# Eight expert weight blocks, not nine, are copied to bf16 in device memory

### What is the reference?

```python
x = layernorm(x + attn(x))          # linear attention, elu(q)+1, elu(k)+1
h = x @ down_w + down_b             # 2048 -> 1024
gate = softmax(top2(softmax(x @ router_w + router_b - cost)))
for k in (0, 1):                    # two experts for each row
    out += gate_k * (gelu(gelu(h) @ w1[e_k] + b1) @ w2[e_k] + b2)
out += 0.1 * (gelu(gelu(h) @ shared_w1 + b) @ shared_w2 + b)
out = out @ up_w + up_b + gelu(x) @ core_w + core_b
x = layernorm(x + out)
# hidden sizes of the experts: 1024, 2048, 3072, 4096, 1024, 2048, 3072, 4096
```

### Which lines change?

Group 11's w2 block leaves the list of copied blocks. The four pieces then hold 4, 1, 2 and 1 blocks where they held 4, 1, 2 and 2, so that the first three pieces are as large as before and each piece begins one group later. `wb` is one block smaller, and the ring reads group 11's w2 as float32 from `wts`, like the blocks ahead of it.

```diff
-CAST = [EX0 + 2 * g + 1 for g in range(11, 20)]
-CAST_PARTS = [CAST[0:4], CAST[4:5], CAST[5:7], CAST[7:9]]
+CAST = [EX0 + 2 * g + 1 for g in range(12, 20)]
+CAST_PARTS = [CAST[0:4], CAST[4:5], CAST[5:7], CAST[7:8]]
```

### What does the profiler show before the change?

The page is one execution under the profiler, slowest core; times in us unless marked ns, Lnnn a source line. Parts: engine busy times, 40 slices in busy tenths (PEclk is TensorE's granted clock), DMA queues, the critical chain, the costliest instruction groups (busy, mean ns, idle before and its releaser), DMA issues.

```text
span 1151.3 us, 19463 instructions; the slowest of 8 cores (1126.9 to 1151.3 us)
## 1 busy us (share of the span) xinstructions
PE 1041.4 (90%) x7106; PEld 583.1 (51%) x7106; DVE 425.8 (37%) x677; ACT 279.3 (24%) x488; POOL 232.7 (20%) x328
## 2 busy tenths in 40 slices
PE   5899999999999999874989989998899998887995
PEld 2344443333434444433667766664566776653442
DVE  0333333645667983200542221221212121122567
ACT  0110133442222344231642111111011111112235
POOL 8000230102001121520112221211122222225000
PEclk9899999999999999896999999999999999998998
DMA  9999999999999999999899999999999999998925
GB/s 143 171 178 163 150 187 129 143 126 154 171 134 161 203 158 111 143 231 179 125 166 187 167 169 193 172 202 212 206 235 233 199 196 230 229 231 272 179 96 197
DMA packets 99285, 205.28 MB, mean 178 GB/s; under 512 B 7601, under 2 KB 12465, under 8 KB 99186
## 3 DMA queue, kind: packets, MB, share of 16 engines
q0 software_dynamic: 78400, 165.70, 87.7%
q1 hardware_dynamic: 20786, 38.25, 10.9%
HBM read 310.61 MB, written 46.40 MB: 310 GB/s over the span
## 4 chain that ended last, share of the span: by engine, by line
PE 67%; DMA 22%; issue 4%; DVE 3%; POOL 2%; ACT 1%; another core or an unknown queue 0%; DVEq 0%; ACTq 0%; SPq 0%; POOLq 0%
PE bk L155 65%; DMA rE<-wts 9%; DMA xg<-rC,slt 3%; DMA rC<-wts 2%; DMA ms<-x 2%; DMA rA<-x 2%; DMA rS<-wts 2%; DVE rA L163 1%; PE bk L849 1%; POOL xg L1822 1%; DMA ms<-xg 1%; DVE ms L163 0%; DVE rA L1472 0%; ACT ms L159 0%; ACT rC L159 0%
## 5 line engine op out<-in xcount | busy, mean ns | idle before, releaser
L159 ACT ACTIVATE rC<-bk,sml 128x192 bf16<-128x192 f32 (+3 forms) x160 | 76.8, 481 | 388.4 <-PE bk L155 385.2
L155 PE MATMUL bk<-rC 128*128 128x512 bf16 (+5 forms) x928 | 153.6, 324 | 4.3 <-DMA rC<-wts 2.8
L155 PE MATMUL bk<-rD,rB 128*128 128x128 bf16 x2048 | 120.5, 220 | 5.3 <-DMA rD<-wts 3.0
L155 PEld LDWEIGHTS bk<-rD,rB 128*128 128x128 bf16 x2048 | 117.2, 99 | 11.1 <-issue 9.8
L155 PEld LDWEIGHTS bk<-rC 128*128 128x128 bf16 (+1 forms) x928 | 88.6, 100 | 63.2 <-issue 11.6
L163 DVE TENSOR_TENSOR rA<-rA,bk 128x512 f32<-128x512 f32 x64 | 43.7, 683 | 168.6 <-PE bk L155 168.6
L155 PE MATMUL bk<-rE,rC 128*128 128x512 bf16 (+1 forms) x424 | 95.5, 379 | 8.6 <-DMA rE<-wts 5.2
L155 PE MATMUL bk<-rC,rE 128*128 128x192 bf16 (+3 forms) x608 | 82.6, 293 | 6.0 <-DMA rE<-wts 6.0
L155 PE MATMUL bk<-rD,rA 128*128 128x512 bf16 x256 | 64.2, 404 | 16.7 <-DMA rA<-x 16.7
L155 PEld LDWEIGHTS bk<-rE,rC 128*128 128x128 bf16 (+1 forms) x424 | 41.2, 99 | 58.9 <-issue 14.1
L155 PEld LDWEIGHTS bk<-rC,rE 128*128 128x128 bf16 x608 | 55.6, 98 | 30.0 <-issue 7.6
(11 more groups left out here) (153 smaller groups left out, 1265.8 us busy)
## 6 DMA issues: line engine op xcount, KB each, us to landing
rE<-wts POOLq DMA_DIRECT2D x62, 512.0 KB
rC<-wts POOLq DMA_DIRECT2D x58, 512.0 KB, 20.0
wb<-wts POOLq DMA_DIRECT2D x36, 512.0 KB
rD<-wts POOLq DMA_DIRECT2D x32, 512.0 KB, 27.8
rS<-wts POOLq DMA_DIRECT2D x30, 512.0 KB, 65.0
rA<-x POOLq DMA_DIRECT2D x16, 512.0 KB, 47.6
yd<-ms SPq DMA_DIRECT2D x16, 512.0 KB, 9.0
out<-rA SPq DMA_DIRECT2D x32, 256.0 KB, 2.4
```

Source lines behind the costliest of these rows:

```text
L155: return e.matmul(o, lt, r, start=a, stop=z, skip_group_check=skip)
L159: return e.activation(o, i, f, **kw)
```

### What were the times without the change?

| What | Value |
|---|---|
| median of 3 runs | 1159.41 us (1158.73 to 1162.0) |
| time of the profiled execution | 1152.96 us |
| its span, slowest core (core 7) | 1151.3 us |
| TensorE busy | 1041.4 us, 90% of the span |
| bytes moved by DMA | 205.28 MB, mean 178 GB/s |
| read from and written to HBM | 310.61 MB and 46.40 MB |
| chain that ended last | PE 67%, DMA 22%, issue 4%, DVE 3% |

### What happened to the run time?

Change in run time: -1.4%.

The kernel with eight copied blocks took 1141.1 us (median of 5 runs) where nine took 1159.41 us. The ratio is 0.9859, 95% interval 0.9821 to 0.9896, which is 16.3 us less (12 to 21). In a second set of runs, beside the first experiments, the ratio was 0.9892 (0.9831 to 0.9953), 12.5 us less. The medians are over all runs, but runs in which one die was held at a lower clock are left out of the ratios and of the means over spans; they were most of the runs of the fourth experiment, which is therefore compared on the other die.

What follows compares the result with a forecast made beforehand. The prediction took the DMA engines to bound the kernel where the change acts. 14.8 us saved less 4 given back made about 10.8, counted as 9 for ring waits: 1150.5 us, with 8 chances in 10 for 1144 to 1159.

Steps and rivals of the forecast that it cites:

- the sum: Whole kernel: 14.8 us of DMA time saved less 4 given back, about 10.8 us, counted as 9.
- the DMA time of a copied block: DMA queue ahead of the scatters: one block fewer frees about 14.8 us, shrinking TensorE's gap from 20 to some 6.
- the float32 load: Around 800 to 850 us: group 11's second matrix read as float32 gives back about 4 us, some hidden behind TensorE.
- the ring: Loads in the ring also wait for places that TensorE frees, so 10.8 us of gain is counted as 9.
- The way to a slower kernel that the forecast named: Before group 11 the ring eats the earlier start, float32 load fully on path: about 4 us later, 1163.5; slower: 0.10.

Runs made afterwards that it cites:

- the first experiments: The first four follow-up runs, on one shared chip, where the nine-block kernel took 1156.26 us; the unchanged eight-block kernel, run again there, took 1142.43 us.
- the fourth experiment: Against the eight-block kernel, the ring read group 12's bf16 copy in place of group 11's second matrix; median 1146.63 us.
- the repeated run: The eight-block kernel run again with nothing changed, beside other follow-up kernels on one chip; 1142.43 us (median of 4), ratio 0.9892 to nine blocks.

### Why was the prediction right in kind and too small?

The main cause of the gain is the one forecast: TensorE no longer stands still before the first expert. That gap was 19.6 us on the mean of the eight cores and is 1.2 us with eight blocks, since the scatters of the expert rows find less in the DMA queue ahead of them: the first rows are read back 21.3 us earlier. Two runs bound it. With the ninth block copied behind the scatters the gap closed as well, yet the kernel took 1165.6 us against 1156.3 with all nine ahead of them: the work came back as waits for the ring's loads. With seven blocks the gap had nothing left to give, and the slowest core's span was 1151.1 us against 1141.3 with eight. So eight gains because it takes DMA work away altogether, and just as much as fits into the gap.

What failed is one term of the sum, the DMA time of a copied block. The forecast took 14.8 us: 2.10 MB written at 142 GB/s, the mean of the stretch from 400 to 450 us. With ten blocks against eight on one chip (eight by leaving a block out of the third piece in place of the last, which took 0.9847 of the time of nine and so gained as much), the first scattered rows came 40.4 us later, 20.2 us for a block. The gap was thus forecast to keep 6 us, and kept 1.2. With 20.2 in the place of 14.8 the forecast's own sum gives 16 us less 1 or 2, against the measured 16.3 and, in the second set of runs, 12.5. That it comes so near is in part luck, as the losses behind the gap were put too low as well: at 4 us for the float32 load and 1.8 for the ring, where the mean lead (how much earlier TensorE reaches a point, on the mean of the eight cores) fell from 17.4 us at the first expert to 9.0 at the combining, and from 18.8 to 11.3 in the repeated run.

The 142 GB/s were wrong in two ways. They count what is written (the page before has 205.28 MB moved where 310.61 MB were read), and a copy within device memory reads 4.19 MB and writes 2.10, all of it on the same memory; and they are a mean over loads into SBUF, which are quicker (178 to 183 GB/s where they are float32 and no copies run), and copies, which are slower (110 to 121 GB/s with ten blocks). The page before has the better price: 310.61 MB read and 46.40 MB written, 310 GB/s over a span in nearly all of which the DMA engines are busy, and 6.29 MB at that rate are 20.3 us. The Trainium skill's HBM Reference (section Specifications) gives each of two streaming cores an effective 358 GB/s; an estimate from that figure is 17.6 us for a block. The measured 20.2 us lies nearer to that than to the forecast's 14.8. That memory bandwidth, and not the DMA engines' handling of both sides, is the limit was not shown.

The term against it was right: a float32 load of group 11's matrix was put at some 4 us. From the sixth expert to the seventh, the stretch that holds group 11, TensorE took 58.8 us with nine blocks and 63.1 with eight, and 58.2 with eight and that matrix read from a bf16 copy. It is no constant, though: with group 12's matrix read as float32 too (seven blocks), the way from the seventh expert to the eighth took 79.7 us against 70.8, 8.9 us more, with waits for loads that stand behind that matrix in the queue.

One effect was left out of the sum, and it adds: after the gap the first product of the first expert ran at a lower clock, 64 matmuls in 7.45 us, and without it in 5.44, with a granted clock in 500 to 550 us of 1.00 after against 0.76 before; the mean lead grows from 17.4 to 19.5 us by the second expert. Another was given 1.8 us and takes more: the ring's and the core weights' loads limit TensorE again from about 670 us on (a wait of 5.5 us there on the mean of the cores, 3.1 before), and the lead falls to 16.7 us by the fourth expert. The way to a slower kernel that the forecast named was the ring eating up the earlier start, with the float32 load on the path in full; the first half of it happened in full only when the ninth block was kept and moved behind the scatters.

Between the combining and the end another few us of the mean lead were lost in the traces (9.0 us at 1033 us, 5.0 at the end of the cores, 11.3 and 8.5 in the repeated run). In that last stretch, on the mean of the cores, TensorE stood idle for 2.7 us before and 5.0 and 4.2 after, and its mean granted clock was 0.94 before and 0.92 after in both; what caused that is open.

### What carries over to other kernels?

Work that is put ahead "for free" is free only up to the next transfer that somebody waits for in the same queue. Look at the DMA share just before it. Here it was about 1 with nine and ten copied blocks, and each block delayed the awaited transfer by 20 us or more; with eight it was 0.81 to 0.99 in 450 to 480 us, and taking out one more brought the first expert only 1.3 us forward. Price a copy from memory to memory by the bytes of both sides (20.3 us here, 20.2 measured), not by the rate of a stretch in which it is mixed with loads (14.8). And try such a count one step beyond either side: here seven, eight and ten blocks took 0.9987, 0.9859 and 1.0118 of the time of nine, each beside runs of nine.

### What did the runs show of the hardware?

A copy in device memory from float32 to bf16 held one core's DMA engines for 20.2 us per 2.10 MB written, with all eight cores copying: with ten blocks the engines of one core moved 110 and 121 GB/s in two stretches with such copies and 234 when they were through, at a busy share of 1.00 and more in both cases. So the busy share did not tell the two apart; the GB/s did.

With hardly a matmul in 510 to 540 us (1.71 us busy) the mean granted clock of that stretch was 0.61, between TensorE's two levels, 1.2 and 2.4 GHz. The Trainium skill's TensorE: Matmul & The Clock Gate (Part 1) states that the lower level is what an idle array falls back to; the traces agree, as the clock was 0.76 in the stretch with a gap of 20.24 us and 1.00 in the same stretch without one.
